# Filler work issued after the value product of each attention step instead of ahead of the next score product, and an epilogue started one turn later

### Which function is being tuned?

```python
x = L0_attn_x                                  # (2, 8192, 1024)
xn = _layernorm(x)
h  = layernorm(xn) * ln_scale + ln_bias        # inside the attention
c_q, c_kv = h @ w_down_q.T, h @ w_down_kv.T    # (2, 8192, 512) each
q, k, v = up-projections of c_q, c_kv          # 16 heads of 64, RoPE on q and k
attn = softmax(q @ k.T / 8) @ v                # per head, 8192 x 8192
s = attn @ w_out.T + xn
# FFN with 8 low-rank experts
gating = softmax(xn @ router_w.T + router_b)
u = xn @ base_w.T + base_b + 2 * lora(xn, gating)
g = u * sigmoid(u)
out = x + s * g
```

### What does the change do?

`pull()` moves from behind the issue of a step's exponential to the end of the step, behind its value matmuls. `epi_gen` starts with a `yield`, so its first piece does nothing, and an epilogue takes five turns instead of four. The arithmetic is the same.

```diff
         def epi_gen(c, g=g):
+            yield
             sc.emit("scalar", (lambda: lambda e: e.activation(
                 rec_sb[64:65, 0:512], av_sb[64:65, 0:512], AF.Ln))(),
                 waits=[f"avc_{g}_{c}"], inc=("A", 1))
...
         for idx in range(TT):
             emit_exp(idx)
-            pull()
             if idx < NK - 16:
                 emit_ktload(g, idx + 16)
             if idx + PF < TT:
                 emit_stream(g, idx + PF, [])
             if idx + 2 < TT:
                 emit_qk(idx + 2)
             emit_av(idx)
+            pull()
         rings.release(("qtd", g % 2), f"qk_{g}_{TT - 1}")
```

### What did one profiled run look like?

How to read it: one execution, slowest core, us unless ns; L and a number is a source line. 1 busy time by engine, 2 the same in 40 slices (tenths; PEclk the granted TensorE clock), 3 DMA queues, 4 the chain that set the end, 5 groups by cost and what they waited for, 6 DMA issues and landing times.

```text
span 3914.9 us, 56291 instructions; the slowest of 8 cores (3898.3 to 3914.9 us)
## 1 busy us (share of the span) xinstructions
PE 2968.5 (76%) x13257; PEld 1019.6 (26%) x13498; DVE 1171.4 (30%) x1958; ACT 2244.6 (57%) x2513; POOL 868.4 (22%) x1495
## 2 busy tenths in 40 slices
PE   1666674788766668878987897789779878989863
PEld 0333321322211123232223222322232232222232
DVE  3566622311167633232023102310330132010054
ACT  2344442578433345756964795489459755989700
POOL 0222213510111144242024103400440143020011
PEclk9877776889677788888988898889779878989887
DMA  4344343422211143443244224423432443262133
GB/s 123 108 128 131 108 100 101 118 53 53 58 47 55 52 119 99 96 112 74 40 105 115 55 58 101 119 37 77 104 99 37 94 105 81 39 163 36 27 114 113
DMA packets 722513, 337.86 MB, mean 86 GB/s; under 512 B 656834, under 2 KB 661186, under 8 KB 722210
## 3 DMA queue, kind: packets, MB, share of 16 engines
q0 software_dynamic: 77712, 220.62, 19.2%
q1 hardware_dynamic: 644498, 113.63, 15.3%
HBM read 266.88 MB, written 67.11 MB: 85 GB/s over the span
## 4 chain that ended last, share of the span: by engine, by line
PE 51%; DVE 19%; ACT 13%; issue 9%; DMA 6%; DVEq 1%; POOL 1%; SPq 0%; ACTq 0%; POOLq 0%
PE ps L1346 13%; PE ps L1318 12%; ACT probs L1333 10%; PE ps L1351 8%; PE ps L1138 6%; PE ps L1084 3%; DVE stage L923 3%; DVE ab_buf L1099 2%; DVE ab_buf L1095 2%; PE ps L604 2%; DVE kts L1113 2%; PE ps L1468 2%; DVE st_s L494 1%; PE ps L1105 1%; PE ps L1388 1%
## 5 line engine op out<-in xcount | busy, mean ns | idle before, releaser
L1333 ACT ACTIVATE probs<-ps 128x1024 bf16<-128x1024 f32 x2048 | 1952.3, 1169 | 832.3 <-PE ps L1323 829.7
L1346 PE MATMUL ps<-probs,vs_r 128*65 128x512 bf16 x2048 | 872.4, 426 | 116.7 <-ACT probs L1333 57.4
L1318 PE MATMUL ps<-qt_d,kt_res 64*128 64x512 bf16 x2048 | 858.4, 420 | 67.5 <-ACT probs L1333 25.4
L1323 PE MATMUL ps<-qt_d,kt_res 64*128 64x512 bf16 x2048 | 860.3, 421 | 0.0
L1351 PE MATMUL ps<-probs,vs_r 128*128 128x512 bf16 x1850 | 765.1, 414 | 0.0
L1318 PEld LDWEIGHTS ps<-qt_d,kt_res 64*128 64x128 bf16 x2048 | 191.7, 94 | 906.3 <-issue 902.6
L1346 PEld LDWEIGHTS ps<-probs,vs_r 128*65 128x65 bf16 x2048 | 227.7, 111 | 685.8 <-issue 685.8
L137 POOL DMA_DIRECT2D vs_h<-vss x256 | 193.4, 760 | 417.0 <-DVE vss L1148 407.2
L137 POOL DMA_DIRECT2D attn_h<-ao_sb x32 | 17.6, 549 | 1137.7 <-DVE ao_sb L1408 806.8
L1362 DVE COPY av_sb<-ps 65x512 f32<-65x512 f32 x32 | 22.0, 686 | 814.5 <-PE ps L1351 814.4
L1148 DVE CAST vss<-ps 128x128 bf16<-128x128 f32 x512 | 149.3, 292 | 366.1 <-PE ps L1138 334.3
(11 more groups left out here) (147 smaller groups left out, 2385.4 us busy)
## 6 DMA issues: line engine op xcount, KB each, us to landing
vs_r<-vs_h SPq DMA_DIRECT2D x2048, 32.0 KB, 1.9
ckv_in<-ckv_h POOLq DMA_DIRECT2D x448, 128.0 KB, 3.0
arena<-xb POOLq DMA_DIRECT2D x32, 512.0 KB, 5.3
arena<-xb SPq DMA_DIRECT2D x32, 512.0 KB, 5.4
trig_r<-trig_c POOLq DMA_DIRECT2D x128, 128.0 KB, 2.8
trig_r<-trig_s POOLq DMA_DIRECT2D x128, 128.0 KB, 3.0
kt_h<-kts POOLq DMA_DIRECT2D x128, 128.0 KB, 2.1
vs_h<-vss POOLq DMA_DIRECT2D x256, 64.0 KB, 2.4
```

The costliest lines, as they stand in the source:

```text
L1318: fn = (lambda cc2, ss, kk2, par2: lambda e: e.matmul(bank(2 * ss), kt_res[0:64, 128 * kk2:128 * (kk2 + 1)], qt_d[0:64, NQ * par2 + 512 * ...
L1323: fn = (lambda cc2, ss, kk2, par2: lambda e: e.matmul(bank(2 * ss + 1), kt_res[64:128, 128 * kk2:128 * (kk2 + 1)], qt_d[64:128, NQ * par2 ...
L1333: fn = (lambda ss, pp: lambda e: e.activation(probs[:, 1024 * pp:1024 * (pp + 1)], ps[:, 1024 * ss:1024 * (ss + 1)], AF.Exp, scale=0.125)) ...
L1346: fn = (lambda sll, pp, kk2: lambda e: e.matmul(bank(6)[0:65, :], statA_ap(sll), probs[:, 1024 * pp:1024 * pp + 512], start=(kk2 == 0), st ...
```

### How long did it take before?

| | before |
|---|---|
| time, median of 2 runs | 3918.55 us (3917.11 to 3919.99) |
| the profiled execution's own time | 3916.42 us |
| its span, slowest core | 3914.9 us |
| spans of the 8 cores | 3898.3 to 3914.9 us |
| PE / ACT / DVE / POOL busy | 76% / 57% / 30% / 22% |
| chain of waits, by engine | PE 51%, DVE 19%, ACT 13%, issue 9%, DMA 6% |
| 1100 to 1200 us: PE / DVE / ACT busy | 66.85 / 72.97 / 33.53 us |
| 1900 to 2000 us: PE / DVE / ACT busy | 94.67 / 5.41 / 96.27 us |

### Did it help?

Run time went up by 1.1%.

The changed kernel took 3964.3 us (median of 7 runs, 3958.03 to 3970.28) against 3924.13 us before (median of 6): 1.0106 times as long, 95% interval 1.0092 to 1.0119. It is some 40 us slower.

A forecast was written before the change was run, and what follows sets the result against it. VectorE was taken to set the pace in the main FFN part. Start 3918.55 us, plus 25 (main FFN pieces), 24 (router pieces) and zero (epilogue), gave about 3968 us, 8 times in 10 between 3925 and 4015.

The forecast's parts named there:

- Only pieces with ScalarE work feel the move: Whole kernel: 32 main FFN pieces, 16 router pieces and 32 epilogues are affected; building keys and values keeps its time.
- Main FFN pieces: FFN main part: score product waits for a later exponential; 7.28 us becomes about 8.1, some 30 pieces, 25 us.
- Router pieces: FFN router: score product waits for one exponential; 4.36 us becomes 5.5 to 6.5, 1.5 more, 16 times, 24 us.
- The epilogue: End of each query block: ScalarE work stays where it stood, broadcast matmuls come one step later; taken as zero.
- The way to end faster: TensorE's idle time hides the added wait; later broadcast saves half a microsecond in 32 epilogues: 3905 us.

### Why was the prediction right in its sum, and where one step was wrong?

The main cause of the 40 us is the FFN in group 1, the second of the eight groups of two heads: from the last eviction of the value banks of group 0 to that of group 1 the time went from 641.8 to 692.0 us. Moving the pieces to the end of the step leaves them where they were on ScalarE and puts their matmuls one attention step later on TensorE. So an attention exponential, and the score product that needs its banks, is caught behind the FFN's own exponential. With the FFN's ScalarE work alone issued one attention exponential later, and all else as in the change, the kernel took 3914.9 us, as long as before (3917.9), and not 3964.3; group 1 fell from 692.0 to 649.3 us. In 200 us of the FFN the score product idled 23 times, 66.8 us in all, until an attention exponential ended (before: 12 times, 4.0 us). The Trainium skill, "PSUM — Partial Sum Buffer", section "Engine vs sequencer instructions", states that the queues of ScalarE and VectorE are strictly first in, first out, and that matmuls start in program order. The trace agrees: after the change an attention exponential started behind the FFN's own one (1208.20 behind 1207.67 us), which had waited 4.82 us for VectorE.

- Only pieces with ScalarE work feel the move: this held. Building keys and values, which has none, kept its pace of 10.2 us per 512 keys away from an epilogue (group 3, core 4, before and after).
- Main FFN pieces, forecast 7.28 to about 8.1 us apart, 25 us in all: 124 of 224 gaps became 8.2 to 8.4 us and 59 stayed at 7.28. From first to last they took 267.3 us before and 288.7 after, and with their ScalarE work alone put back group 1 lost 21.4 us. Right in the mechanism, 4 us too large.
- Router pieces, forecast 1.5 us more each, 24 us in all: the gap went from 4.36 to 5.90 us, and from first to last they took 98.2 us before and 122.7 after. Putting their ScalarE work back, on top of that of the main pieces, was worth 21.3 us of group 1. Right.
- The epilogue, the division by the softmax sum of a finished query block, "I take that as zero": wrong as a mechanism, though near zero in its net. The extra empty turn alone makes the kernel 80 us faster (3838.1 us), nearly all of it in groups 2 to 6, which have no FFN (1842.1 to 1763.3 us). The move takes most of that back: with both, these groups took 1830.3 us, 67 more than with the empty turn alone. So two terms of 79 and 67 us stood behind what was put down as nothing, and that their difference was only 12 us was luck. The prediction had seen that the broadcast comes one step later, and counted only that it need not wait for ScalarE; it did not ask what ScalarE would do in the meantime. There, too, one more attention exponential was caught: in an epilogue without other work TensorE waited 1.51 us more ahead of the broadcast, and ScalarE ran out of scores, 2.10 us idle instead of 0.86. Much of both terms may have come through TensorE's clock, which these waits went with (last section).
- The way to end faster, that the later broadcast saves half a microsecond in each epilogue: an epilogue without other work cost 1.5 us more (its query block 67.52 us against 66.03), so this failed. Half a microsecond in 32 epilogues is also 16 us, which gives some 3902 us and not the 3905 of the forecast.

From the kernel with the empty turn alone, the move adds 124 us (3822.6 to 3946.6, mean span of the 8 cores): 41 in group 1, 67 in groups 2 to 6, 13 in group 7, 3 in group 0. With the ScalarE work of every kind of piece issued one exponential later, the moved kernel took 3830.0 us, so all of that is due to the distance. The good part of the change was the `yield`: it lets one attention exponential more go ahead of the epilogue's logarithms, whose operands VectorE has only just evicted.

Left open: with the FFN's distances as before, group 1 stayed at some 650 us (641.8 before), 649.3 in the moved kernel and 651.4 with the empty turn alone, while it took 634.8 us with all distances restored in the moved kernel. How the turns fall to the generators there was not tested. Nor was it taken apart what happens beside the building of keys and values. The timelines are of epilogues without other work, where the empty turn saves 2.4 us (66.03 to 63.59); of the 17 us that it saves in group 4 the largest part, 8.6 us, lies in the first query block, where the building runs (96.2 to 87.6). In the change the block without building became 1.5 us longer in groups 4 to 6, while the whole group became some 3.6 us shorter (368.7 to 365.1). That the same order of the engines explains this too is not shown.

### What carries over to other kernels?

When a piece of side work crosses engines, it has one place in each engine's queue, and in this kernel the distance between these places, not either place alone, set what it blocked. Moving the point where it is issued can leave one place and shift the other: write down, for each engine, between which two main instructions the piece stood and stands. It is worth trying to put work whose operands have only just been made one main instruction later on the engine that has to wait for them; here one empty turn was worth 2%. A change of two edits has to be measured edit by edit, because the good one can lie hidden under the bad one.

### What did the runs show that was not expected?

- One `yield` that does nothing, in 32 epilogues, saved 80 us, 2.5 us each, more than the 1.35 us that one of the logarithm and exponential pairs takes on ScalarE (0.63, 0.62 and the gap between).
- TensorE's clock went with it. It has two levels here, 1.2 and 2.4 GHz (granted 0.5 and 1.0). After the idle times around an epilogue without other work it fell to the lower one: for 6.8 us before, 10.2 us in the change and 3.4 us with the empty turn alone. In groups 2 to 6 on core 4:

| | us | granted clock | time at the lower clock, us |
|---|---|---|---|
| before | 1842.1 | 0.86 | 509 |
| empty turn alone | 1762.4 | 0.92 | 294 |
| both (the change) | 1830.7 | 0.88 | 437 |
| move alone | 1855.5 | 0.87 | 498 |
| move and empty turn, all ScalarE work put back | 1769.2 | 0.91 | 314 |

Behind an epilogue without other work the attention exponentials start 1.53 us apart at the lower clock and 0.93 at the higher. By these figures, as an estimate, the 215 us less at the lower clock that the empty turn brings are some 140 steps and up to 84 us, as much as the 80 us measured; and the 143 us more that the move then brings are up to 56 of its 68 us. Beside the building the steps are longer (some 1.9 us at the higher clock and 2.4 at the lower, in the second block of group 4), so this is an upper figure. Much of what the waits cost may have come through the clock; no run separates the two.
- The length of one wait does not tell where the clock falls. The value product behind the 1.73 us idle ran 0.61 us long before, at the lower clock, and 0.38 us in the changed kernel behind an idle of the same length, at the higher; there the clock fell a microsecond later.
- The FFN's main pieces do not all get slower: 59 of 224 gaps are still 7.28 us, the pace at which VectorE does not wait, and 124 are 8.2 to 8.4.
